# Scratch-bank waits that hold only where their unit runs, the copy of the projected values on VectorE, and another order of the work

### What does this kernel compute?

```python
def local_attention(q, k, v):          # windows of 64 tokens; each looks at itself and the one before
    sim = jnp.einsum('bhwid,bhwjd->bhwij', bq, bk)
    sim = jnp.where(mask, -jnp.finfo(sim.dtype).max, sim)
    return jnp.einsum('bhwij,bhwjd->bhwid', jax.nn.softmax(sim, axis=-1), bv)
def layer(x, ...):
    q, k, v = split(shift_token(x) @ wqkv)          # 8 heads of 64
    q, k = rotary_xpos(l2norm(q) * qs, l2norm(k) * ksc)
    x = x + local_attention(q, k, v) @ wo
    h = layernorm(shift_token(x)) * lg + lb
    a, g = split(h @ w1 + b1)                       # 341 hidden features each
    return x + (a * gelu(g)) @ w2 + b2
def ssm_block(x):
    u = rmsnorm(x); h_t = lam * h_(t-1) + u_t @ B.T
    x = x + h @ C.T + D_skip * u
    z = rmsnorm(x); return x + (silu(z @ w1.T) * (z @ w3.T)) @ w2.T
x = x + 0.5 * ffn(layernorm(x))     # two layers
x = x + ssm_block(layernorm(x))
x = x + 0.5 * ffn(layernorm(x))     # two layers
```

### Which lines change?

Three things change. The entries of the input and state space units keep their bank waits only where the entry's own unit runs in that step (a second `if of_unit(...)` around them). The copy of the projected values out of PSUM (`v_copy`) moves from ScalarE to VectorE. And the lists of all five engines and the numbers of nearly all banks are laid out anew; the operations themselves, their counts and sizes, and the number of steps stay. The core of the diff:

```diff
--- before.py
+++ after.py
-        B_IN_TURN = 7
-        B_IN_CENT = 4
-        B_IN_VAR = 2
-        B_P = (1, 5, 2, 5, 1, 3, 5, 2)
-        B_KSUM = 7
...
-        B_V = (0, 1, 5, 3)
-        B_SCORE = ((7, 4), (0, 2), (6, 4), (3, 0))
-        B_T = ((2, 5), (2, 4), (3, 1), (2, 6))
-        B_PV = (6, 6, 7, 6)
...
+        B_IN_TURN = 6
+        B_IN_CENT = 0
+        B_IN_VAR = 5
+        B_P = (7, 4, 4, 0, 7, 5, 3, 1)
+        B_KSUM = 4
...
+        B_V = (1, 6, 0, 3)
+        B_SCORE = ((7, 4), (0, 2), (3, 7), (1, 2))
+        B_T = ((0, 0), (7, 2), (7, 2), (6, 0))
+        B_PV = (3, 6, 6, 1)
+        B_WO = 1
+        B_CENT = 6
...
-        B_S_VAL = (0, 5, 7)
...
+        B_S_VAL = (6, 2, 1)
...
         X = sb("X", [D, TOKENS])
...
@@ -582,320 +582,335 @@
                 mm.then_inc(fin_turned, 1)
 
             def step(k):
+                if item(k - 4):
+                    pe.wait_ge(swap_done, 8 * (k - 4) + 2)
+                project(k - 4, 2)
                 if item(k - 5):
                     pe.wait_ge(probs_copied, 8 * (k - 5) + 2)
-                if item(k - 4):
-                    pe.wait_ge(swap_done, 8 * (k - 4) + 2)
+                if of_unit(k - 3):
+                    pe.wait_ge(in_ready, k - 2)
+                if of_unit(k - 3):
+                    pe.wait_ge(in_sq, k - 2)
                 project(k - 4, 3)
+                if of_unit(k - 11):
+                    if item(k - 6):
+                        pe.wait_ge(f_ln, k - 5)
+                ssm_product(k - 11, "xms", "xsq", B_S_XMS, mean_w, s_sq[:])
                 if item(k - 5):
                     pe.wait_ge(shift_ready, 4 * (k - 5) + 3)
-                if of_unit(k - 11):
-                    pe.wait_ge(S["xln"], k - 10)
+                turn_probs(k - 5, 1, 0)
+                if item(k - 5):
+                    pe.wait_ge(shift_ready, 4 * (k - 5) + 3)
                 values_out(k - 5, 0)
-                if item(k - 6):
-                    pe.wait_ge(f_ln, k - 5)
-                if item(k - 5):
-                    pe.wait_ge(shift_ready, 4 * (k - 5) + 3)
-                if of_unit(k - 2):
-                    pe.wait_ge(in_ready, k - 1)
-                if of_unit(k - 2):
-                    pe.wait_ge(in_sq, k - 1)
+                if item(k - 5):
+                    pe.wait_ge(shift_ready, 4 * (k - 5) + 4)
                 q_sum(k - 4)
                 if item(k - 5):
                     pe.wait_ge(shift_ready, 4 * (k - 5) + 4)
+                turn_probs(k - 5, 1, 1)
+                if of_unit(k - 11):
+                    if of_unit(k - 11):
+                        pe.wait_ge(S["xln"], k - 10)
+                ssm_gate(k - 11, 0)
+                if of_unit(k - 11):
+                    if item(k - 4):
...
+                if of_unit(k - 11):
+                    if item(k - 5):
+                        pe.wait_ge(probs_copied, 8 * (k - 5) + 4)
+                ssm_value(k - 11, 1)
+                if of_unit(k - 11):
+                    if item(k - 4):
+                        pe.wait_ge(swap_done, 8 * (k - 4) + 4)
...
-                if item(k - 4):
-                    pe.wait_ge(q_ln, k - 3)
-                ssm_gate(k - 11, 2)
-                if item(k - 4):
-                    pe.wait_ge(swap_done, 8 * (k - 4) + 4)
-                ssm_value(k - 11, 1)
-                if item(k - 5):
-                    pe.wait_ge(probs_copied, 8 * (k - 5) + 1)
-                if item(k - 4):
-                    pe.wait_ge(swap_done, 8 * (k - 4) + 3)
-                if of_unit(k - 11):
-                    pe.wait_ge(S["silu"], 3 * (k - 11) + 1)
-                turn_probs(k - 5, 1, 0)
-                if of_unit(k - 11):
-                    pe.wait_ge(S["silu"], 3 * (k - 11) + 2)
+                project(k - 4, 6)
+                if of_unit(k - 11):
+                    if of_unit(k - 11):
+                        pe.wait_ge(S["gated"], 3 * (k - 11) + 2)
                 ssm_down(k - 11, 0)
-                if item(k - 6):
-                    pe.wait_ge(x_added, k - 5)
+                if of_unit(k - 11):
+                    if item(k - 4):
...
+                gate(k - 6, 0)
+                if item(k - 6):
+                    pe.wait_ge(f_hn, k - 5)
+                if item(k - 6):
+                    pe.wait_ge(f_sq, k - 5)
+                if item(k - 5):
+                    pe.wait_ge(o_copied, 4 * (k - 5) + 2)
+                gate(k - 6, 1)
+                if item(k - 4):
+                    pe.wait_ge(v_copied, 4 * (k - 4) + 1)
+                if of_unit(k - 11):
+                    pe.wait_ge(S["gated"], 3 * (k - 11) + 3)
+                project(k - 4, 7)
+                if item(k - 5):
+                    pe.wait_ge(probs_copied, 8 * (k - 5) + 2)
+                if item(k - 6):
+                    pe.wait_ge(probs_copied, 8 * (k - 6) + 8)
+                if item(k - 4):
+                    pe.wait_ge(swap_done, 8 * (k - 4) + 4)
+                if of_unit(k - 11):
+                    pe.wait_ge(S["silu"], 3 * (k - 11) + 3)
+                gate(k - 6, 2)
+                if item(k - 6):
...
                 act.wait_ge(q_ln, g + 1)
                 nc.scalar.activation(rq_rows[:], rq_rows[:], ACT.Exp, scale=-0.5).then_inc(q_root_done, 1)
 
-            def v_copy(g, m):
-                if not item(g):
-                    return
-                act.wait_ge(v_ready, TILES * g + m + 1)
-                if g:
-                    act.wait_ge(o_ready, TILES * (g - 1) + m + 1)
-                if g:
-                    act.wait_ge(v_a_loaded, 32 * (g - 1) + 32)
-                nc.scalar.activation(v_b[:, m, :, :], bank(B_V[m]).rearrange("p (h d) -> p h d", d=DH), ACT.Copy).then_inc(v_copied, 1)
+
 
             def exps(g, m, half):
...
 
             def step(k):
-                ln_square(k - 6)
                 copy_probs(k - 5, 0, 1)
+                ssm_square(k - 11, "xsq", "xp")
+                ln_log(k - 6)
+                ln_exp(k - 6)
+                square(k - 4, 2)
+                square(k - 4, 3)
                 ssm_log(k - 11, "xln", "xms", B_S_XMS, F_RMS)
-                square(k - 4, 2)
-                ln_log(k - 6)
-                square(k - 4, 3)
+                copy_probs(k - 5, 1, 0)
                 ssm_exp(k - 11, "xr", "xln")
-                ln_exp(k - 6)
                 exps(k - 5, 2, 0)
                 q_log(k - 4)
-                v_copy(k - 4, 0)
+                ssm_silu(k - 11, 0)
+                copy_probs(k - 5, 1, 1)
+                in_copy(k - 2)
                 copy_out(k - 5, 0)
-                in_square(k - 1)
                 square(k - 4, 4)
...
-                copy_probs(k - 5, 3, 1)
                 ssm_log(k - 10, "yln", "yms", B_S_YMS, F_RMS)
-                v_copy(k - 4, 1)
+                exps(k - 4, 0, 0)
                 ssm_exp(k - 10, "yr", "yln")
-                v_copy(k - 4, 2)
-                v_copy(k - 4, 3)
-                copy_out(k - 5, 3)
-                exps(k - 4, 0, 0)
+                exps(k - 4, 0, 1)
...
                     dve.wait_ge(sin_done, QKC * g + c - 1)
                 nc.vector.stream_shuffle(t_swap[:, c % 2, :], bank(B_P[c]), SWAP).then_inc(swap_done, 1)
 
+            def v_copy(g, m):
+                if not item(g):
+                    return
+                dve.wait_ge(v_ready, TILES * g + m + 1)
+                if g:
+                    dve.wait_ge(o_ready, TILES * (g - 1) + m + 1)
+                if g:
+                    dve.wait_ge(v_a_loaded, 32 * (g - 1) + 32)
+                nc.vector.tensor_copy(v_b[:, m, :, :], bank(B_V[m]).rearrange("p (h d) -> p h d", d=DH)).then_inc(v_copied, 1)
+
             def k_normalize(g, p):
                 if not item(g):
...
             def step(k):
-                masked_max(k - 5, 1)
-                ssm_scan(k - 11)
-                invert_sums(k - 5, 0, 0)
-                cosine(k - 4, 0)
-                swap(k - 4, 0)
-                cosine(k - 4, 1)
-                swap(k - 4, 1)
-                invert_sums(k - 5, 0, 1)
-                add_attention_shifted(k - 6)
-                ssm_skip(k - 11)
-                invert_sums(k - 5, 1, 0)
-                ssm_add(k - 11)
-                masked_max(k - 5, 2)
-                masked_max(k - 5, 3)
-                invert_sums(k - 5, 1, 1)
                 cosine(k - 4, 2)
+                ssm_scale(k - 11, "z", "xr", S_FW)
                 swap(k - 4, 2)
                 normalize(k - 6)
-                ssm_scale(k - 11, "z", "xr", S_FW)
+                invert_sums(k - 5, 2, 0)
                 affine(k - 6)
                 cosine(k - 4, 3)
-                invert_sums(k - 5, 2, 0)
+                ssm_glu(k - 11, 0)
                 swap(k - 4, 3)
-                ssm_glu(k - 11, 0)
-                add_attention(k - 6)
+                v_copy(k - 4, 0)
                 ssm_glu(k - 11, 1)
+                ssm_glu(k - 11, 2)
                 cosine(k - 4, 4)
```

(220 more changed lines are left out.)

386 lines of the change are left out of this document (118 added, 268 removed).

### What does the profiler show before the change?

The page is one execution under the profiler, slowest core; times in us unless marked ns, Lnnn a source line. Parts: engine busy times, 40 slices in busy tenths (PEclk is TensorE's granted clock), DMA queues, the critical chain, the costliest instruction groups (busy, mean ns, idle before and its releaser), DMA issues.

```text
span 781.7 us, 19444 instructions
## 1 busy us (share of the span) xinstructions
PE 693.2 (89%) x6408; PEld 445.2 (57%) x6408; DVE 531.1 (68%) x1849; ACT 591.8 (76%) x1690; POOL 552.7 (71%) x464
## 2 busy tenths in 40 slices
PE   4567798989898989999999999998989898989765
PEld 1225566656565656556556565565657565666533
DVE  3256586868777686867859769686777767686513
ACT  3245797887878787888978978878787878787841
POOL 3295988698968895777765758669986889595300
PEclk9987999999999999999999999999999999999987
DMA  7202030302020301111001020130202020100200
GB/s 199 67 0 56 1 83 1 87 2 57 0 56 1 83 2 28 29 32 43 1 15 42 0 42 15 31 98 2 56 1 56 1 56 1 42 2 6 51 14 28
DMA packets 16050, 27.15 MB, mean 35 GB/s; under 512 B 2312, under 2 KB 9936, under 8 KB 14928
## 3 DMA queue, kind: packets, MB, share of 16 engines
q1 hardware_dynamic: 15952, 25.90, 13.4%
HBM read 8.08 MB, written 1.05 MB: 12 GB/s over the span
## 4 chain that ended last, share of the span: by engine, by line
PE 60%; DVE 19%; issue 12%; POOL 4%; ACT 3%; DMA 0%; DVEq 0%; SPq 0%; POOLq 0%; ACTq 0%
DVE sc L1255 8%; PE psum L250 7%; PE psum L461 6%; PE psum L251 6%; PE psum L252 6%; PE psum L529 6%; PE psum L477 4%; PE psum L451 4%; PE psum L490 4%; PE psum L536 3%; DVE t_swap L1226 3%; PE psum L406 2%; DVE t_cos L1218 2%; POOL t_sin L1540 2%; DVE ha_hi L1308 2%
## 5 line engine op out<-in xcount | busy, mean ns | idle before, releaser
L1540 POOL TENSOR_TENSOR t_sin<-t_swap,rope_l 128x512 f32<-128x512 f32 x128 | 164.4, 1284 | 62.7 <-DVE t_swap L1226 61.6
L1013 ACT ACTIVATE pr<-sc,shift 128x128 f32<-128x128 f32 x512 | 198.3, 395 | 4.7 <-DVE shift L1255 3.4
L1565 POOL TENSOR_TENSOR pr<-pr,r_sum 128x512 f32<-128x512 f32 x128 | 133.5, 1044 | 78.5 <-DVE r_sum L1266 77.8
L1255 DVE CUSTOM_DVE_ANT_0 sc<-psum,mask,neg_rq 128x128 f32<-128x128 f32 x512 | 141.8, 346 | 47.5 <-PE psum L451 47.1
L1023 ACT ACTIVATE prT<-psum 128x512 f32<-128x512 f32 x128 | 74.2, 590 | 64.9 <-PE psum L461 64.2
L1218 DVE TENSOR_TENSOR t_cos<-psum,rope_l 128x512 f32<-128x512 f32 x128 | 86.8, 678 | 44.7 <-ACT sq L961 38.9
L461 PE MATMUL psum<-ident,pr 128*128 128x128 f32 x512 | 79.5, 290 | 31.5 <-DVE t_swap L1226 25.8
L461 PEld LDWEIGHTS psum<-ident,pr 128*128 128x128 f32 x512 | 64.2, 149 | 70.3 <-issue 36.6
L1013 ACT ACTIVATION_READ_ACCUMULATOR pr<-sc,shift 128x1 f32 x512 | 99.6, 195 | 0.0
L1226 DVE STREAM_SHUFFLE t_swap<-psum 128x512 f32<-128x512 f32 x128 | 93.8, 733 | 0.0
L1557 POOL TENSOR_TENSOR q_sb<-t_cos,t_sin 128x512 f32<-128x512 f32 x64 | 84.1, 1324 | 5.2 <-PE psum L451 2.7
(11 more groups left out here) (128 smaller groups left out, 1438.6 us busy)
## 6 DMA issues: line engine op xcount, KB each, us to landing
v_a<-v_b SPq DMA_DIRECT2D x16, 512.0 KB, 4.5
v_a<-v_b SPq DMA_DIRECT2D x16, 256.0 KB, 5.3
w_qk<-in_w_qk SPq DMA_DIRECT2D x4, 512.0 KB, 4.1
H<-XS SPq DMA_DIRECT2D x16, 128.0 KB, 4.0
H<-XS SPq DMA_DIRECT2D x16, 127.5 KB, 3.4
w<-in_w SPq DMA_DIRECT2D x4, 341.0 KB, 4.4
X<-in_x SPq DMA_DIRECT2D x4, 256.0 KB, 4.9
w_v<-in_w_v SPq DMA_DIRECT2D x4, 256.0 KB, 5.7
```

What stands on the lines that cost most here:

```text
L1013: e = nc.scalar.activation(pr[:, m % 2, i, :], sc[:, m % 2, i, :], ACT.Exp, bias=shift[:, m % 2, i:i + 1], scale=-1.0, accum_out=p_sum[:, ...
L1255: op = nc.vector.tensor_tensor_reduce(sc[:, m % 2, i, :], psum[:, B_SCORE[m][h], p * 128:(p + 1) * 128], mask[:, m % 2, :], neg_rq[:, m, p ...
L1540: nc.gpsimd.tensor_tensor(seq_view(t_sin[:, c % 2, :]), seq_view(t_swap[:, c % 2, :]), rope_l[:, layer_of(g), t:t + 1, :].to_broadcast([12 ...
L1565: nc.gpsimd.tensor_tensor(p, p, r_sum[:, m % 2, heads].unsqueeze(2).to_broadcast([128, HALF, 128]), ALU.mult)\
```

### How long did it take before?

| | |
|---|---|
| median of 3 runs | 785.38 us (784.2 to 787.87) |
| profiled execution | 783.57 us, span 781.7 us |
| mean granted TensorE clock | 0.967 |
| busy: PE | 693.2 us, 89% |
| busy: PEld (weight load) | 445.2 us, 57% |
| busy: DVE (VectorE) | 531.1 us, 68% |
| busy: ACT (ScalarE) | 591.8 us, 76% |
| busy: POOL (GpSimd) | 552.7 us, 71% |
| chain that ended last | PE 60%, DVE 19%, issue 12%, POOL 4%, ACT 3% |

### What was expected?

The prediction took TensorE to set the time, its gap without state space units being nearly all one recurring wait. It summed 785.4 - 26 + 7 = 766 us, range 752 to 785.

### Did it help?

The kernel now needs 4.5% less time.

| | before | after |
|---|---|---|
| median | 785.55 us (4 runs, 784.2 to 787.87) | 750.63 us (4 runs, 746.99 to 754.27) |
| ratio, 95% interval | | 0.9553, 0.95 to 0.9606 |
| profiled execution, span | 783.57, 781.7 us | 749.72, 747.9 us |
| busy PE, DVE, ACT, POOL | 693.2, 531.1, 591.8, 552.7 us | 684.6, 574.6, 563.8, 552.9 us |
| mean granted clock | 0.967 | 0.986 |

What follows compares the result with a forecast made beforehand.

Steps and rivals of the forecast that it cites:

- The wait on the fourth shuffle is the stall: Before the state space block's second value product, idle in such steps: TensorE's transposes wait on VectorE, 23.2 us in 9 times.
- 26 us are on the path: TensorE's shuffle waits: up to 23.2 us, about 26 with the steps in the ramps, lie on the path setting the end.
- 7 us come back through GpSimd and the gate products: Gate products still need the same step's normalised input; GpSimd, busy 33.71 of 40 us, may limit weight-splitting steps: 7 us back.
- The copies cost little on the path: 64 value copies, 0.58 us each, move 37 us from ScalarE to VectorE, which has 11 us free in 40.
- strongest other side: TensorE meets two new 1.5 us waits in each of 16 steps: 48 us less 26, 807 us; chance of slower 0.12.

### Why the prediction named the right kind of cause and missed the size

What made the kernel faster is that TensorE no longer stops at bank waits of entries that do nothing. In the kernel before, every step without state space units held TensorE at such waits, and TensorE sets the time (37.66 of 40 us busy before, 39.4 of 40 with the waits guarded). With the 25 waits guarded, and order, banks and copies as before, the kernel took 752.44 us, ratio 0.9556 (0.9523 to 0.9589), beside 750.63 us and 0.9553 (0.95 to 0.9606) for the whole change. The guards are enough for the gain, but they aren't its only way: the new order, banks and copies without guards took 757.87 us.

The forecast was 766 us: 26 us off for one wait, 7 us given back, nothing for anything else. Two steps of it failed. It priced the stall at the wait alone, and it had no term for the ramp, the time up to the first output projection.

**"The wait on the fourth shuffle is the stall": right as a reading, wrong as a cause on its own.** The wait was there, 2.57 us a step, and it is gone. But with it alone guarded the kernel took 783.27 us, 0.9975 of before: behind it stood two more waits of empty entries, on ScalarE's `oT` (0.73 us) and on VectorE's `XS` (1.37 us). They stood close to the named one in TensorE's list and ended about when it did: in the step read before, VectorE wrote `XS` from 282.63 to 283.30 us, and TensorE had gone on at 283.19. A trace puts the stall down to one wait; the others show only when that one is gone. That the forecast still named the right side is due to the change, which guards them all.

**"26 us are on the path": the wait was read rightly, but the stall cost more.** The ten waits on that shuffle add up to 25.8 us. The guards alone took 33 us off the measured time and 31.6 us off the span of the profiled execution. The usual interval from one output projection to the next fell from 40.4 us in two steps and 41.2 to 41.4 in six others to 37.5, by 2.9 and by 3.7 to 3.9 us for a stall of 2.57. What parts the two kinds of step is TensorE's clock: the six longer intervals show a mean granted clock of 0.96 and the two shorter ones 1.00. After some of the stalls the granted clock was at the lower level, 1.2 GHz, for a time, after others not. Before, the windows at two such stalls, and 1 us of the second:

```profile
200.00:205.00 5.00, 3.53 (x20) 3.07 (x21) 2.85 (x8) 2.87 (x11) 4.85 (x5) 1.00 0.00 0
240.00:245.00 5.00, 3.12 (x12) 2.87 (x13) 3.23 (x9) 2.30 (x10) 4.70 (x4) 0.66 0.00 0
242.00:243.00 1.00, 1.00 (x6) 1.00 (x7) 1.00 (x3) 0.00 (x1) 0.92 (x2) 0.50 0.00 0
```

With the guards alone the clock is 1.00 throughout these steps. The forecast left this out, although the windows before showed 0.96 beside 1.00. It makes about 5.4 us in six intervals. Another 4.7 us fell at the end of the pipeline, in the last interval and behind it; a wait of 2.69 us for ScalarE's `oT` in that interval is gone as well. The remaining 0.3 us a step aren't assigned.

**"7 us come back through GpSimd and the gate products": right for the guards alone, in the steps that it named, and nearly in size.** With the guards alone the two intervals in which GpSimd also splits the projection weights took 40.2 us for 37.5. There GpSimd worked without a gap for more than 20 us, and TensorE waited for its scaled probabilities (0.94 us) and its split input (0.84 us) and for keys that hang on it (0.50 us). That is 5.4 us in all, against the 7 taken back. It came through the transposes and the first projection, not through the gate products. In the stretch from 240 to 280 us GpSimd went from 33.71 to 37.30 us busy and held nothing up. In the whole change, with GpSimd's list laid out anew as well, no usual interval is longer than 38.6 us for 38.0, so that little of this is left.

For the guards alone the sum is then 26 us for the waits, 5 for the clock, 5 at the end and 3 not assigned, less 5 for GpSimd and 1 for a later start: 33 us, an estimate from the traces, beside 31.6 us between the spans and 33 us between the medians.

**"The copies cost little on the path": not borne out at the places tried.** In the old order with guards they took the kernel from 752.4 to 765.8 us; taken back to ScalarE in the new order they took it from 750.6 to 758.2 us. In both orders the place at which a copy stood decided, and the 11 us free in 40 said nothing about it. What the copies cost where the new order has them isn't known by itself.

**The ramp: a term that the forecast put at nothing without a reason.** The new order begins the first projection after two units' input work and not three. Before and after:

```profile
33.42 0.78 PE L250 MATMUL psum<-H_hi,w_qk_lo 128*128 128x512 f32 x1
```

```profile
23.74 0.76 PE L250 MATMUL psum<-H_hi,w_qk_lo 128*128 128x512 f32 x1 [2.42 <-DVE XS L1209]
```

The first output projection follows 15 us earlier. With the guards alone it is as late as before:

```profile
103.01 1.45 PE L490 MATMUL psum<-oT,w_o 128*128 128x512 f32 x3
```

```profile
87.72 1.55 PE L490 MATMUL psum<-oT,w_o 128*128 128x512 f32 x3
```

```profile
103.84 1.02 PE L490 MATMUL psum<-oT,w_o 128*128 128x512 f32 x2
```

And still the two kernels take about the same time, because the new order gives 14 us back between the first and last output projection: 631.8 us against 617.4 with the guards in the old order. Two long waits and what follows them make 8.8 us of that (intervals of 45.7 for 41.8 us and of 42.4 for 37.5). The other intervals are mostly 0.4 to 1.2 us longer each, and two are 2.3 us shorter, those of the weight splits. When the third unit's input work was put ahead of the first projection again, in part, the first output projection came 5 us later, and the median of the runs was 748.85 us, no higher than with the whole change; so the runs don't show that the ramp's 15 us reach the measured time in full. The forecast's strongest other side, two new waits of 1.5 us in every step, did not come.

**How the parts add up.** The kernel before took 785.6 us; with the guards alone 752.4; with new order, banks and copies alone 757.9 (about 1 us of the stall is left a step, since this order reaches those waits later); with all 750.6. In the profiled executions the whole change took 33.8 us off the span: 15.3 before the first output projection, 15.6 between the first and the last, 2.9 behind it. The last two make 18.5 us, next to the 19 that the forecast had for a pipeline without the ramp. That is luck: it is the stall and its clock less two long waits and slightly longer intervals, and the forecast had none of these but the wait. So guards and order take the same stall away and can't be added there; the earlier start is the order's own, and its own steady part pays most of it back.

### What carries over to other kernels?

A wait that guards a buffer for an operation must be conditional on that operation: in a pipeline whose stages are skipped at times, the skipped stages' waits still hold the engine. They can end at nearly the same time, so remove them as a group; removing the one that the trace names moves the stall to the next. When a stall of the limiting engine is priced, add what its clock does behind it (here 0.9 us for 2.57, in six of eight usual steps). When another engine gets busier, price it step by step: here GpSimd cost nothing in most steps and 2.7 us in each of the two in which it had more to do. Time won in the ramp counts only if the steady part keeps it; compare the intervals from step to step before adding the two.

### What did the runs show of the hardware that was not expected?

A VectorE operation with both inputs in SBUF took 4.78 us beside GpSimd and 1.56 us in its other three executions. It is line 1347 of the kernel after (`X<-XS,X`, 128x512); min, median, max in ns:

```profile
L1347 DVE SCALAR_TENSOR_TENSOR X<-XS,X x4: 1564/1564/4777, 271.1 to 433.0; 128x512 f32<-128x512 f32 x4
```

In the slowest, VectorE's timeline and then GpSimd's (start, us):

```profile
270.34 0.75 DVE L1341 SCALAR_TENSOR_TENSOR XS<-psum,par,XS 128x512 f32<-128x512 f32 x1 [0.19 <-PE psum L529]
271.13 4.78 DVE L1347 SCALAR_TENSOR_TENSOR X<-XS,X 128x512 f32<-128x512 f32 x1
```

```profile
270.66 1.03 POOL L1582 TENSOR_TENSOR pr<-pr,r_sum 128x512 f32<-128x512 f32 x1
271.65 1.26 POOL L1557 TENSOR_TENSOR t_sin<-t_swap,rope_l 128x512 f32<-128x512 f32 x1
272.88 2.48 POOL L1571 TENSOR_TENSOR k_sb<-t_cos,t_sin 128x512 f32<-128x512 f32 x2
```

The operation began at 271.13 while GpSimd ran, and ended at 275.91, 0.55 us behind a run of GpSimd operations without a gap that ended at 275.36. The operation in front of it, with one input in PSUM, took 0.75 us beside the same kind of GpSimd work. In the kernel before, the four executions took at most 1234 ns. TensorE's long wait of 3.6 us ended with this operation; ahead of the other, of 3.0 us, an operation of the same kind (`XS<-XS,X`) also shows 4.78 us. In the run with the third unit's input work moved, three such operations took about 4.79 us, and TensorE had three long waits; in the other five traces none of them took more than 1.89 us, and no wait of TensorE on such an operation took more than 0.7 us. The Trainium skill, "SBUF — State Buffer", section "SBUF: two separate sides", says that a VectorE operation with two SBUF inputs and a GpSimd operation that reads SBUF exclude each other for the whole instruction, and that whichever starts first gets the port. The trace agrees as far as VectorE's operation ended only behind GpSimd's; three more GpSimd operations began after it had started. It was read from traces and not tried by itself.

TensorE's clock shows its two levels in the rows above. At the stall that ended at 241.88 us, the granted clock was 1.00 up to 241 us, while TensorE stood still; it was 0.50 from 242 to 244 us, with TensorE busy again, and 1.00 from 245 us. At the stall of the same length that ended at 201.47 us it stayed at 1.00. The Trainium skill, "TensorE: Matmul & The Clock Gate", section "Part 1: The HAM clock gate", says that the gate passes either half or all of the pulses; the levels of 0.50 and 1.00 agree.
